# A two-layer binarized convolution kernel: reordering the work of its steps and moving the choice of rows to GpSimd

### What is the reference?

```python
# layer 0: each pixel's 512-vector is compared with 512 dictionary rows
f = gn(x)
sim = einsum('bchw,nc->bnhw', f / norm(f), dic / norm(dic))
dist = (1 - sim) * 0.5
index = argmin(dist); replace = min(dist) < 0.625
x = x + where(replace, dic[index], f)
# layer 1: binary depthwise 3x3, batch norm, binary 1x1, batch norm
y = batchnorm1(depthwise3x3(sign(gn(x)), sign(w_dw)))
y = batchnorm2(conv1x1(sign(y), sign(w_pw)))
x = x + y
```

### What was edited?

The choice between pixel and dictionary row leaves VectorE (four operations, at the end of a block's last step) for GpSimd (eight operations, seven of them counted by the semaphore `pick`, at the head of the next block's first step, directly ahead of the gather). The chain of the scale starts five steps earlier in the image (statistics end with step 20 instead of 24) and its operations are laid out one to three at a time between other work of steps 21 to 26. Within a step: VectorE rounds a unit one step later and ahead of the top search; ScalarE takes signs at the head of its step and the two signs of a unit's result a step later; the four squares of a block lie in one step each, and their additions on GpSimd follow them, the last one in the next block's second step; packing comes ahead of the subtraction for the first unit. In the last image the first four units take a step each instead of half a step, and the products follow later. In the diff below the splitting of `group_scale` is cut to the new functions' names.

```diff
@@ -68,17 +68,17 @@
 STEPS = NB * NT
 MEAN_AT = 7
 TOTAL = STEPS * (NI + 1)
-SCALE_AT = 27
-MEANS_FREE = 9
+LAST_STAT = 20
+MEANS_FREE = 7
 BLOCKS = NB * NI
-SQUARES = {1: (0,), 2: (1,), 3: (2, 3)}
+PICKS = 7
 
 
 def unit_step(q, i):
 
     if q < NI - 1:
         return STEPS * (q + 1) + 8 + 2 * i
-    return STEPS * NI + (8 + i // 2 if i < KC else 6 + i)
+    return STEPS * NI + 8 + i
 
 
 def product_step(q, u, m):
@@ -87,7 +87,7 @@
         return STEPS * (q + 1) + 9 + 2 * KC * (u + 1) + m // 2 * 2
     if q < NI - 1:
         return STEPS * NI + 8 + m // 4
-    return STEPS * NI + 10 + KC * u + m // 2
+    return STEPS * NI + 9 + KC * (u + 1) + m // 2
 
 
 def by_step(entries):
@@ -106,8 +106,8 @@
 def stat_step(p, n):
 
     if p == 1:
-        return n * (SCALE_AT - 3) // (NB * KC)
-    return STEPS * (p - 1) + SCALE_AT - 2 - NB * KC + n
+        return n * (LAST_STAT + 1) // (NB * KC)
+    return STEPS * (p - 1) + LAST_STAT + 1 - NB * KC + n
 
 
 STATS = by_step((stat_step(p, n), (p, n)) for p in range(1, NI) for n in range(NB * KC))
@@ -414,9 +415,29 @@
                 pool.tensor_tensor(plane_rows(u, k, r0, r1), halves[:, i % 2, 0, 0:r1 - r0],
                                    halves[:, i % 2, 1, 0:r1 - r0], ALU.add).then_inc(pack_ok, 1)
 
+            def choose(g):
+
+                s = g % 2
+                m = tops[:, s, :, 0]
+                pool.wait_ge(top_used, NT * g + NT)
+                pool.wait_ge(norm_used, g + 1)
+                pool.tensor_scalar(q_min[:], m, 0.0, Q_FACTOR, ALU.min, ALU.mult).then_inc(pick, 1)
+                pool.tensor_scalar(row_f[:], top_at[:, s, :, 0], 1.0, 1.0, ALU.add, ALU.mult)
+                pool.wait_ge(pick, PICKS * g + 1)
+                pool.tensor_tensor(q_min[:], q_min[:], m, ALU.mult).then_inc(pick, 1)
+                pool.wait_ge(pick, PICKS * g + 2)
+                pool.tensor_tensor(q_min[:], q_min[:], n2[:, s], ALU.subtract).then_inc(pick, 1)
+                pool.wait_ge(pick, PICKS * g + 3)
+                pool.tensor_scalar(taken[:], q_min[:], 0.0, 1.0, ALU.is_lt, ALU.mult).then_inc(pick, 1)
+                pool.wait_ge(pick, PICKS * g + 4)
+                pool.tensor_tensor(row_f[:], row_f[:], taken[:], ALU.mult).then_inc(pick, 1)
+                pool.wait_ge(pick, PICKS * g + 5)
+                pool.tensor_copy(row_at[:, s], row_f[:]).then_inc(pick, 1)
+                pool.tensor_scalar(kept[:, s], taken[:], -1.0, 1.0, ALU.mult, ALU.add).then_inc(pick, 1)
+
             def gather(g):
 
-                pool.wait_ge(pick, 4 * g + 4)
+                pool.wait_ge(pick, PICKS * g + 6)
                 at_least(pool, back_ok, KC * (g - 1))
                 for t in range(NT):
                     pool.indirect_dma_start(rows[:, g % 2, t, :], None, table[:, :],
@@ -432,20 +453,23 @@
             pool.wait_ge(dve_setup, 3)
             for step in range(TOTAL):
                 g, t = step // NT, step % NT
+                for q, i in UNITS.get(step, []):
+                    if i == 0:
+                        pack(q, i)
+                if 0 < g <= BLOCKS and t == 0:
+                    choose(g - 1)
+                    gather(g - 1)
+                if 0 < g < BLOCKS and t == 1:
+                    add_squares(g, 3)
                 if g + 1 < BLOCKS:
+                    if t >= 2:
+                        add_squares(g + 1, t - 1)
                     low(g + 1, t)
                 for q, i in UNITS.get(step + 1, []):
-                    pack(q, i)
+                    if i:
+                        pack(q, i)
                 for q, i in UNITS.get(step, []):
                     add_bias(q, i)
-                if g + 1 < BLOCKS:
-                    if t == NT - 2:
-                        add_squares(g + 1, 1)
-                    if t == NT - 1:
-                        add_squares(g + 1, 2)
-                        add_squares(g + 1, 3)
-                if g < BLOCKS and t == NT - 1:
-                    gather(g)
 
 
         @block.scalar
@@ -488,10 +512,7 @@
 
             def square(g, k):
 
-                if k >= 2:
-                    act.wait_ge(acc, 3 * g + 1)
-                else:
-                    at_least(act, acc, 3 * g)
+                at_least(act, acc, 3 * g + (1 if k >= 2 else k - 1))
                 a.activation(sq_ring[:, k % 2], X[:, slot(g), k, block_px(g)], ACT.Square,
                              bias=aff_q[:, slot(g), 1, k:k + 1],
                              scale=aff_q[:, slot(g), 0, k:k + 1]).then_inc(sq_ok, 1)
@@ -547,21 +568,24 @@
             for step in range(TOTAL):
                 g, t = step // NT, step % NT
                 p, s = step // STEPS, step % STEPS
+                for q, i in UNITS.get(step + 1, []):
+                    if i:
+                        signs(q, i)
                 if g + 1 < BLOCKS:
                     norm_chunk(g + 1, t)
                     high(g + 1, t)
-                if p + 1 < NI and s == SCALE_AT:
-                    root_of_variance(p + 1)
-                for q, i in UNITS.get(step - 1, []):
+                for q, i in UNITS.get(step - 2, []):
                     mids(q, i, 1)
                     mids(q, i, 0)
-                for q, i in UNITS.get(step + 1, []):
-                    signs(q, i)
                 if returned(step + 1):
                     g_again(*returned(step + 1))
                 if g + 1 < BLOCKS:
-                    for k in SQUARES.get(t, ()):
-                        square(g + 1, k)
+                    square(g + 1, t)
+                for q, i in UNITS.get(step + 1, []):
+                    if i == 0:
+                        signs(q, i)
+                if p + 1 < NI and s == LAST_STAT + 4:
+                    root_of_variance(p + 1)
                 if p + 1 < NI and s == STEPS - NT - 1:
                     act.wait_ge(stat, (p + 1) * STAT_STEPS + 9)
 
@@ -649,8 +673,12 @@
...
-                dve.wait_ge(stat, n + 2)
+
+            def group_square(p):
+                dve.wait_ge(stat, p * STAT_STEPS + 2)
+
+            def group_second(p):
...
@@ -658,28 +686,36 @@
...
-            def group_scale(p):
+            def root_inverse(p):
...
+            def root_quotient(p):
+            def root_refined(p):
+            def root_halved(p):
+            def norm_scale(p):
+            def norm_shift(p):
+            def norm_scaled(p):
...
-                dve.wait_ge(stat, n + 9)
...
@@ -688,27 +724,14 @@
             def top(g, t):
 
                 dve.wait_ge(sim_ok, NT * g + t + 1)
+                if t == 0:
+                    at_least(dve, pick, PICKS * (g - 1))
                 v.max(tops[:, g % 2, t], sim[t % 2][:]).then_inc(top_ok, 1)
 
             def where(g, t):
 
                 dve.wait_ge(top_ok, NT * g + t + 1)
                 v.max_index(top_at[:, g % 2, t], tops[:, g % 2, t], sim[t % 2][:]).then_inc(top_used, 1)
-
-            def choose(g):
-
-                s = g % 2
-                m = tops[:, s, :, 0]
-                dve.wait_ge(top_used, NT * g + NT)
-                dve.wait_ge(norm_used, g + 1)
-                v.scalar_tensor_tensor(q_min[:], m, 0.0, m, ALU.min, ALU.mult).then_inc(pick, 1)
-                dve.wait_ge(pick, 4 * g + 1)
-                v.scalar_tensor_tensor(taken[:], q_min[:], Q_FACTOR, n2[:, s], ALU.mult,
-                                       ALU.is_lt).then_inc(pick, 1)
-                dve.wait_ge(pick, 4 * g + 2)
-                v.tensor_scalar(kept[:, s], taken[:], -1.0, 1.0, ALU.mult, ALU.add).then_inc(pick, 1)
-                v.scalar_tensor_tensor(row_at[:, s], top_at[:, s, :, 0], 1.0, taken[:], ALU.add,
-                                       ALU.mult).then_inc(pick, 1)
 
             def keep(g, k):
 
@@ -761,41 +784,63 @@
...
             for step in range(TOTAL):
                 g, t = step // NT, step % NT
                 p, s = step // STEPS, step % STEPS
-                more = p + 1 < NI
+                after = s - LAST_STAT if p + 1 < NI else 0
+                if after == 1:
+                    group_means(p + 1)
+                if after == 3:
+                    group_spread(p + 1)
+                if after == 4:
+                    group_variance(p + 1)
+                if after == 5:
+                    root_inverse(p + 1)
+                if after == 6:
+                    norm_scale(p + 1)
                 for q, u, m in PRODUCTS.get(step - 1, []):
                     finish(q, u, m)
-                if more and s == SCALE_AT:
-                    group_variance(p + 1)
+                for q, i in UNITS.get(step - 1, []):
+                    round_lower(q, i)
+                if after == 3:
+                    group_square(p + 1)
+                if after == 5:
+                    root_quotient(p + 1)
+                if after == 6:
+                    norm_shift(p + 1)
                 if g < BLOCKS:
                     if t == NT - 1:
                         take_norm(g)
                     top(g, t)
```

(71 more changed lines are left out.)

### Where does the old version spend its time?

One profiled execution on the slowest core, in us unless ns is written; L12 is line 12 of the kernel. 1 busy time (PEld: TensorE's weight loads), 2 busy tenths in 40 slices (PEclk: granted clock), 3 DMA queues, 4 the chain that ended last, 5 costly groups with the idle time before them and its releaser, 6 DMA issues.

```text
span 2939.2 us, 44280 instructions
## 1 busy us (share of the span) xinstructions
PE 2691.5 (92%) x13695; PEld 1374.2 (47%) x13936; DVE 2569.7 (87%) x5355; ACT 2199.7 (75%) x3234; POOL 2198.5 (75%) x2189
## 2 busy tenths in 40 slices
PE   2888999999999999999999999999999999999989
PEld 1444444444445444444444444444444444444443
DVE  7897989989898898989989898898998989897775
ACT  3677787787777777777777878778788777778755
POOL 3777787787777877777787777778778777778754
PEclk9999999999999999999999999999999999999999
DMA  7442564555555555465455556556555555544333
GB/s 285 155 134 86 188 217 169 192 206 176 190 193 199 176 195 196 172 215 185 174 203 194 184 178 209 180 180 218 176 190 203 181 182 199 200 164 166 108 115 143
DMA packets 249276, 534.59 MB, mean 182 GB/s; under 512 B 22721, under 2 KB 22721, under 8 KB 249026
## 3 DMA queue, kind: packets, MB, share of 16 engines
q1 hardware_dynamic: 208082, 397.50, 38.5%
q0 software_dynamic: 40960, 134.25, 14.2%
HBM read 397.45 MB, written 135.27 MB: 181 GB/s over the span
## 4 chain that ended last, share of the span: by engine, by line
POOL 21%; ACT 21%; DVE 19%; PE 17%; issue 12%; another core or an unknown queue 7%; DMA 2%; SPq 0%; DVEq 0%; POOLq 0%; ACTq 0%
PE dwp L891 9%; POOL rows L422 7%; POOL g_lo L391 7%; ACT g_ring L478 4%; ACT sq_ring L495 4%; ACT g_hi L485 4%; ACT g_sel L502 4%; POOL plane L414 3%; POOL X L400 3%; ACT halves L520 3%; DVE lower L733 3%; DVE X L726 2%; DVE back L718 2%; DVE X L742 2%
## 5 line engine op out<-in xcount | busy, mean ns | idle before, releaser
L849 PE MATMUL sim<-dT_hi,g_hi 128*128 128x512 f16 x2048 | 780.0, 381 | 16.6 <-DVE top_at L696 11.0
L850 PE MATMUL sim<-dT_lo,g_hi 128*128 128x512 f16 x2048 | 779.5, 381 | 0.0
L851 PE MATMUL sim<-dT_hi,g_lo 128*128 128x512 f16 x2048 | 778.5, 380 | 0.0
L391 POOL TENSOR_TENSOR g_lo<-g_ring,g_hi 128x512 f16<-128x512 f32 x512 | 592.8, 1159 | 72.1 <-ACT g_hi L485 69.5
L891 PE MATMUL dwp<-plane,diag 128*128 128x512 bf16 x2304 | 563.2, 390 | 75.4 <-POOL plane L414 73.7
L422 POOL DMA_INDIRECT rows<-table,row_at x512 | 492.4, 962 | 176.0 <-issue 97.2
L908 PE MATMUL pwp<-mid,pw 128*128 128x512 fp8e4 x2048 | 483.8, 379 | 2.0 <-ACT mid L532 1.1
L532 ACT ACTIVATE mid<-lower,bn_b,bn_i 128x512 fp8e4<-128x512 bf16 x256 | 208.2, 813 | 355.5 <-DVE lower L733 355.4
L478 ACT ACTIVATE g_ring<-X,aff_g 128x512 f32<-128x512 f32 x512 | 410.7, 802 | 63.5 <-DVE aff_q L681 35.0
L691 DVE MAX8 tops<-sim 128x8 f32<-128x512 f32 x512 | 353.8, 691 | 100.4 <-PE sim L851 100.0
L485 ACT ACTIVATE g_hi<-X,aff_g 128x512 f16<-128x512 f32 x512 | 410.4, 802 | 10.3 <-PE sim L851 10.3
(11 more groups left out here) (93 smaller groups left out, 3369.2 us busy)
## 6 DMA issues: line engine op xcount, KB each, us to landing
x_next<-in_x SPq DMA_DIRECT2D x480, 256.0 KB, 5.5
X<-in_x SPq DMA_DIRECT2D x96, 1024.0 KB, 7.2
out<-X SPq DMA_DIRECT2D x96, 1024.0 KB, 5.7
X<-in_x SPq DMA_DIRECT2D x64, 512.0 KB, 5.3
out<-X SPq DMA_DIRECT2D x64, 512.0 KB, 3.2
rows<-table,row_at POOLq DMA_INDIRECT x512, 5.7
rows<-in_L_conv_negative_dict SPq DMA_DIRECT2D x1, 1024.0 KB, 6.0
X<-in_L_conv_w_pw SPq DMA_DIRECT2D x1, 1024.0 KB, 7.8
```

The costliest lines, as they stand in the source:

```text
L391: pool.tensor_tensor(g_lo[:, g % 2, k], g_ring[:, k % 2], g_hi[:, g % 2, k], ALU.subtract).then_inc(lo_ok, 1)
L849: t_.matmul(sim[t % 2][:], g_h, dT_hi[:, k], start=(k == 0), stop=False)
L850: t_.matmul(sim[t % 2][:], g_h, dT_lo[:, k], start=False, stop=False)
L851: last = t_.matmul(sim[t % 2][:], g_l, dT_hi[:, k], start=False, stop=(k == KC - 1))
```

### How long did it take before?

| | before |
|---|---|
| time, median of 3 runs | 2941.36 us (2940.15 to 2942.06) |
| the profiled execution: its own time; its span | 2941.12 us; 2939.2 us |
| TensorE (PE) busy | 2691.5 us, 92% |
| VectorE (DVE) busy | 2569.7 us, 87% |
| ScalarE (ACT) busy | 2199.7 us, 75% |
| GpSimd (POOL) busy | 2198.5 us, 75% |

### What was predicted before the run?

TensorE was taken to bound the plain stretches (19.13 of 20 us). About 4 us for each of 15 images (60 us), plus 8 us in the first image, less 8 us in the last, gave 2941 - 60 = 2881 us, range 2830 to 2945.

### What happened to the run time?

The edit hardly moved the run time (+0.43%).

The kernel became slightly slower, by 0.4%: 2951.40 us (median of 6 runs, 2949.88 to 2954.54) against 2939.86 us of the kernel before on the same chip. The ratio is 1.0043, with a 95% interval of 1.0030 to 1.0056. The forecast was 2881 us.

What follows compares the result with a forecast made beforehand.

Steps and rivals of the forecast that it cites:

- GpSimd gives part of the gain back, being nearly level with TensorE: Plain stretches: with the choice, GpSimd reaches 18.9 of 20 us, nearly level with TensorE's 19.13, and returns part of the gain.
- The price of the choice: On GpSimd, eight small operations at about 0.24 us each, with some gaps, come to about 2.3 us per block (estimate).
- Most of the 4.4 us at the change of scale comes back: Once per image, TensorE loses some 4.4 us; moving the scale's chain earlier returns most, about 4 us for 15 images each.
- Dependent small operations on GpSimd cost near 0.5 us each, as on VectorE: Slower route: choice takes 4 us per block, GpSimd exceeds TensorE's time, total near 2990 us; slower was given 0.18.
- The first image gains 8 us: First image: some 8 us gained; freeing VectorE of the choice was to count mainly there.
- Later units in the last image cost 8 us: Last image: its later units were to cost about 8 us, subtracted from the gain.
- Earlier signs trim the wait for the packed plane, 4 us per image: Waits for the packed plane, 51.8 us over 13 images, 4 us each, should be trimmed by earlier signs.

### Why was the prediction wrong?

The main cause of the outcome is that GpSimd had no time to spare for the choice. With the choice put back on VectorE alone the kernel takes 2854.6 us; with eight operations of the same sizes added on GpSimd, whose results nobody reads, it takes 2951.0 us, as the changed kernel does (2951.4 us). Those 94 to 96 us undo the 85 us that the rest of the change gains on the kernel before (2939.4 us).

By the profiled spans the forecast missed by 69 us: 42 us in the 15 images between the first and the last, 16 us in the first and 12 us in the last.

- *GpSimd gives part of the gain back, being nearly level with TensorE.* This is the step that failed: GpSimd took back more than the whole gain. The price of the choice was right: 2.3 us per block forecast, and 1.67 us of work, 0.40 us of gaps within the chain and 0.43 us ahead of the gather measured, 2.5 us. What was wrong is to compare busy time with busy time. GpSimd's remaining idle time is not free: it lies in gaps between gathers (87.2 us in 13 images) and in waits for ScalarE (104 us), while ScalarE waits 494 us for GpSimd's additions. Without the choice GpSimd waited 2.1 us per block for the choice at the gather, which is what it had to spare; the choice takes 2.5 us, and what is over, with the waits that it sets off, makes a block 0.8 us longer (174.7 us per image for 168.4). How 0.4 us over becomes 0.8 us was not taken apart.
- *Most of the 4.4 us at the change of scale comes back.* 1.2 us per image came, net of what the choice costs. The chain's earlier start did part of its work: ScalarE's wait for the scale, 27.9 us in 13 images, is gone, and the granted clock is 1.00 for 0.91. (The forecast put that at 1.8 us, 9% of the whole stretch of 20 us; of the 16.52 us busy in it, 9% is 1.5 us.) But TensorE's wait for VectorE's residual stayed (22.3 us in 13 images for 25.6), because the sum `std` in the scale's chain on VectorE now waited 3.9 us (median) for GpSimd. Formed by a reduction it takes 0.14 us, that wait is gone, and the changed kernel takes 2918.6 us.
- *Dependent small operations on GpSimd cost near 0.5 us each, as on VectorE*, was the forecast's route to the slower side, with 2990 us. It did not occur: on GpSimd an operation of the choice takes 0.19 to 0.24 us, as forecast, and the time came out slower all the same. Dependence wasn't what made them slow on VectorE either: the two that took 0.65 and 1.05 us there take 0.20 and 0.28 us, in the same chain on VectorE, with the choice put back there, where GpSimd has come to the gather and waits for them.
- *The first image gains 8 us.* It lost 7.6 us up to its mean (217.8 to 225.4 us). Taking the choice off GpSimd leaves that at 225.7 us, so the choice isn't its cause; which part of the new order is wasn't tried.
- *Later units in the last image cost 8 us.* The last image lost 19.8 us, and not by the later units. The rounding of a depthwise unit had moved behind VectorE's residual additions, which wait for the pointwise products; where units come in every step, that is a loop through TensorE and VectorE of 5.52 us, and 3.90 us with the rounding put back. With that alone the changed kernel takes 2929.6 us, and its last image 81.0 us, against 82.3 us before the change.
- *Earlier signs trim the wait for the packed plane, 4 us per image*, was named but not added into the sum. The wait grew from 51.8 to 64.9 us in 13 images. With the choice on VectorE it is 1.1 us: 3.9 us per image, the largest single part of the 7.6 us that the reordering alone gains. So this gain was there once GpSimd kept up, and it was larger than what came back of the residual's wait at the change of scale (25.6 to 17.5 us in 13 images).

The Trainium skill's page "SBUF — State Buffer", section "Who interferes with whom", says that a VectorE instruction with two SBUF inputs contends with a GpSimd instruction that reads SBUF, and that a reduction never does on this chip. The trace agrees with both: 4.1 us for the sum of two tiles, 0.14 us for the reduction at the same place.

### What carries over to other kernels?

An engine that shows 77% busy may have much less to spare than the other 23%: count the waits in which it has all its work done (here 2.1 us in a block of 21 us, seen only after the choice was taken off it), not the idle share. Before work is moved to an engine, that engine can be asked directly, by adding operations of the same size whose results nobody reads. And an operation that is moved a step later in one engine's order must be looked at where its neighbours come closest: what was harmless with a unit in every second step cost 1.6 us per step where a unit comes in each.

### What did the hardware show?

A small VectorE operation with two operands in SBUF, the sum of two 128x4 tiles, did not get its turn between back-to-back instructions of GpSimd: it waited through four of them, 4.56 us, and ended as the fourth did, though GpSimd went straight on with a small copy. In seven other images of the changed kernel it ended at the same place, just ahead of that copy, after 3.88 to 4.57 us. The Trainium skill's page "SBUF — State Buffer", section "Terms", speaks of a lock that is held for a whole instruction; here the wait went over several. With the choice back on VectorE the same wait fell on another such operation of the chain, the product `quot`, 4.19 us on average.
